# A four-layer space-time attention block with a mixture of experts: first layer's input steps and the step orders of four engines

## What was changed

The input norm of half 0 (`normal.c00`), and the moments and the norm of half 1 (`stats.c10`, `normal.c10`), leave the list of first steps on VectorE. The first now stands behind `rest.s00` of the first layer and the other two behind `rest.s01`; GpSimd's part of `stats.c10` stands behind `bias.s00`. The order lists of all four engines, for the layers and for the last layer with the expert stage, are replaced. In them the eight `glow` steps of a layer become two, and the five of the last layer none. No instruction other than those is removed or added, and no shape changes. The hunks of ScalarE are left out here; they permute its steps alone.

```diff
@@ -103,66 +103,66 @@
 
 ORDERS = {
     "PE": """
-        score.s00 glow.s00 head.t10- more.s00 lead.t10- tail.t10- mix.t10- score.s01 head.s00 more.s01 out.t10-
-        head.s01 tail.s00 lead.s00 mix.s00 lead.s01 tail.s01 mix.s01 glow.s01 glow.s02 out.s00 turn.s10
-        project.s10 glow.s03 turn.t00 fold.s10 values.t00 project.t00 score.s10 values.s10 more.s10 fold.t00
-        score.s11 more.s11 head.s10 lead.s10 score.t00 tail.s10 head.s11 mix.s10 more.t00 tail.s11 lead.s11
-        mix.s11 out.s10 head.t00 tail.t00 glow.s05 glow.s04 lead.t00 turn.t10 mix.t00 project.t10 out.t00
-        values.t10 fold.t10 score.t10 glow.s07 glow.s06 more.t10 turn.s00+ project.s00+ fold.s00+ values.s00+
+        score.s00 more.s00 head.t10- score.s01 tail.t10- lead.t10- mix.t10- head.s00 more.s01 out.t10- head.s01
+        lead.s00 tail.s00 mix.s00 tail.s01 lead.s01 mix.s01 out.s00 turn.s10 project.s10 turn.t00 values.t00
+        fold.s10 project.t00 score.s10 values.s10 more.s10 fold.t00 score.s11 glow.s03 more.s11 head.s10
+        score.t00 tail.s10 lead.s10 mix.s10 head.s11 tail.s11 lead.s11 mix.s11 more.t00 out.s10 head.t00
+        tail.t00 lead.t00 mix.t00 turn.t10 project.t10 out.t00 glow.s06 fold.t10 score.t10 more.t10 values.t10
+        turn.s00+ project.s00+ fold.s00+ values.s00+
     """,
     "DVE": """
-        soft.s00 rest.s00 divide.t10- divide.t11- soft.s01 rest.s01 out.t10- stats.f10- divide.s00 final.f10-
+        soft.s00 rest.s00 divide.t10- divide.t11- soft.s01 rest.s01 out.t10- stats.f10- final.f10- divide.s00
         stats.s10 divide.s01 normal.s10 out.s00 stats.t00 normal.t00 project.s10 project.t00 soft.s10 rest.s10
-        soft.s11 rest.s11 divide.s10 soft.t00 divide.s11 rest.t00 out.s10 stats.t10 normal.t10 divide.t00
+        soft.s11 rest.s11 soft.t00 divide.s10 divide.s11 rest.t00 out.s10 stats.t10 divide.t00 normal.t10
         divide.t01 project.t10 out.t00 stats.f00 final.f00 stats.s00+ soft.t10 normal.s00+ rest.t10 project.s00+
     """,
...
     "POOL": """
-        bias.s00 stats.f10- stats.s10 stats.t00 project.s10 bias.s10 bias.f00 project.t00 stats.t10 project.t10
-        stats.f00 stats.s00+ project.s00+ bias.f10
+        stats.f10- bias.s00 stats.s10 bias.s10 stats.t00 bias.f00 project.s10 project.t00 bias.f10 stats.t10
+        project.t10 stats.f00 stats.s00+ project.s00+
     """,
 }
 
 
 TAIL = {
     "PE": """
-        score.s00@0 head.t10-@0 more.s00@0 lead.t10-@0 tail.t10-@0 score.s01@0 mix.t10-@0 more.s01@0 out.t10-@0
-        head.s00@0 tail.s00@0 lead.s00@0 mix.s00@0 tail.s01@0 head.s01@0 glow.s04@0 lead.s01@0 mix.s01@0
-        glow.s02@0 out.s00@0 turn.s10@0 project.s10@0 turn.t00@0 fold.s10@0 project.t00@0 values.t00@0
-        score.s10@0 more.s10@0 fold.t00@0 values.s10@0 score.s11@0 head.s10@0 more.s11@0 lead.s10@0 head.s11@0
-        score.t00@0 tail.s10@0 mix.s10@0 more.t00@0 tail.s11@0 lead.s11@0 mix.s11@0 out.s10@0 glow.s00@0
-        head.t00@0 tail.t00@0 lead.t00@0 mix.t00@0 turn.t10@0 project.t10@0 out.t00@0 fold.t10@0 score.t10@0
-        more.t10@0 turn.e00@0 logits.e00@0 values.t10@0 place.e00@0 head.t10@0 lead.t10@0 tail.t10@0 mix.t10@0
-        glow.s01@0 out.t10@0 turn.e10@0 logits.e10@0 place.e10@3 glow.s03@19
+        score.s00@0 more.s00@0 head.t10-@0 lead.t10-@0 tail.t10-@0 score.s01@0 mix.t10-@0 more.s01@0 out.t10-@0
+        head.s00@0 tail.s00@0 tail.s01@0 lead.s00@0 head.s01@0 mix.s00@0 lead.s01@0 mix.s01@0 out.s00@0
+        turn.s10@0 project.s10@0 turn.t00@0 values.t00@0 fold.s10@0 project.t00@0 score.s10@0 fold.t00@0
+        more.s10@0 place.e10@3 values.s10@0 score.s11@0 more.s11@0 head.s10@0 score.t00@0 tail.s10@0 more.t00@0
+        lead.s10@0 mix.s10@0 head.s11@0 tail.s11@0 lead.s11@0 mix.s11@0 out.s10@0 head.t00@0 lead.t00@0
+        tail.t00@0 mix.t00@0 turn.t10@0 project.t10@0 out.t00@0 fold.t10@0 score.t10@0 more.t10@0 turn.e00@0
+        logits.e00@0 values.t10@0 head.t10@0 place.e00@0 tail.t10@0 lead.t10@0 mix.t10@0 out.t10@0 turn.e10@0
+        logits.e10@0
     """,
     "DVE": """
         soft.s00@0 rest.s00@0 divide.t10-@0 divide.t11-@0 soft.s01@0 rest.s01@0 out.t10-@0 stats.f10-@0
-        divide.s00@0 final.f10-@0 divide.s01@0 stats.s10@0 normal.s10@0 out.s00@0 stats.t00@0 normal.t00@0
-        project.s10@0 project.t00@0 soft.s10@0 rest.s10@0 soft.s11@0 rest.s11@0 divide.s10@0 soft.t00@0
-        divide.s11@0 rest.t00@0 out.s10@0 stats.t10@0 divide.t00@0 normal.t10@0 divide.t01@0 project.t10@0
-        out.t00@0 stats.f00@0 final.f00@0 stats.e00@0 soft.t10@0 rest.t10@0 normal.e00@0 rank.e00@0 place.e00@0
-        divide.t10@0 divide.t11@0 out.t10@0 stats.f10@0 final.f10@0 stats.e10@0 rank.e10@0 normal.e10@0
-        origin.e00@1 place.e10@3 origin.e10@24 merge.e00@47 merge.e10@47
+        final.f10-@0 divide.s00@0 stats.s10@0 divide.s01@0 normal.s10@0 out.s00@0 stats.t00@0 normal.t00@0
+        project.s10@0 project.t00@0 soft.s10@0 rest.s10@0 soft.s11@0 rest.s11@0 soft.t00@0 divide.s10@0
+        divide.s11@0 rest.t00@0 out.s10@0 stats.t10@0 origin.e10@24 divide.t00@0 normal.t10@0 divide.t01@0
+        project.t10@0 out.t00@0 stats.f00@0 origin.e00@1 merge.e00@47 final.f00@0 soft.t10@0 place.e10@3
+        stats.e00@0 rank.e00@0 normal.e00@0 rest.t10@0 place.e00@0 divide.t10@0 divide.t11@0 merge.e10@47
+        out.t10@0 stats.f10@0 final.f10@0 stats.e10@0 normal.e10@0 rank.e10@0
     """,
...
     "POOL": """
-        bias.s00@0 stats.f10-@0 stats.s10@0 stats.t00@0 project.s10@0 project.t00@0 bias.s10@0 bias.f00@0
-        stats.t10@0 project.t10@0 bias.f10@0 stats.f00@0 stats.e00@0 send.e00@0 send.e02@0 send.e01@0 send.e06@0
-        send.e03@0 send.e07@1 stats.f10@1 send.e05@1 send.e04@1 stats.e10@1 send.e10@1 send.e14@2 send.e11@2
-        send.e15@2 send.e17@3 send.e16@4 send.e13@5 send.e12@8
+        stats.f10-@0 send.e13@5 send.e05@1 bias.s00@0 stats.s10@0 send.e14@2 bias.s10@0 stats.t00@0 send.e07@1
+        bias.f00@0 project.s10@0 project.t00@0 send.e12@8 send.e11@2 stats.t10@0 stats.f10@1 send.e04@1
+        bias.f10@0 project.t10@0 stats.f00@0 stats.e00@0 stats.e10@1 send.e00@0 send.e02@0 send.e03@0 send.e01@0
+        send.e15@2 send.e17@3 send.e16@4 send.e06@0 send.e10@1
     """,
 }
 
@@ -190,14 +190,21 @@
     return [key for i in range(TICKS + 1) for key in placed[i] + [("tick", last, E, 0, i)][:TICKS - i]]
 
 
+INPUT_STEPS = {
+    ("DVE", ("rest", 0, S, 0, 0)): [("normal", 0, C, 0, 0)],
+    ("DVE", ("rest", 0, S, 0, 1)): [("stats", 0, C, 1, 0), ("normal", 0, C, 1, 0)],
+    ("POOL", ("bias", 0, S, 0, 0)): [("stats", 0, C, 1, 0)],
+}
+
+
 def all_steps(engine):
     first_steps = [
         ("glow", 0, S, 0, 9), ("stats", 0, S, 0, 0), ("stats", 0, C, 0, 0), ("normal", 0, S, 0, 0), ("turn", 0, S, 0, 0),
-        ("project", 0, S, 0, 0), ("normal", 0, C, 0, 0), ("stats", 0, C, 1, 0), ("normal", 0, C, 1, 0),
-        ("fold", 0, S, 0, 0), ("part", 0, S, 0, 0), ("values", 0, S, 0, 0),
+        ("project", 0, S, 0, 0), ("fold", 0, S, 0, 0), ("part", 0, S, 0, 0), ("values", 0, S, 0, 0),
     ]
-    return [key for key in first_steps if key[0] in TAKES[engine] and (engine, key[2]) != ("ACT", C)] + [
+    steps = [key for key in first_steps if key[0] in TAKES[engine] and (engine, key[2]) != ("ACT", C)] + [
         key for n in range(DEPTH - 1) for key in layer_steps(n, engine)] + tail_steps(engine)
+    return [key for step in steps for key in [step] + INPUT_STEPS.get((engine, step), [])]
 
 
 USES = {"project": (4, 0, 0, 0), "values": (0, 0, 0, 2), "score": (0, 1, 0, 0), "turn": (0, 0, 2, 0),
```

More of the change, by code:

```diff
@@ L119 @@
     "ACT": """
-        head.t10- soft.s00 tail.t10- head.s00 rest.s00 out.t10- soft.s01 head.s01 tail.s00 rest.s01 tail.s01
+        head.t10- soft.s00 tail.t10- head.s00 out.t10- rest.s00 soft.s01 head.s01 tail.s00 rest.s01 tail.s01
         out.s00 normal.s10 turn.s10 normal.t00 turn.t00 part.s10 values.t00 values.s10 soft.s10 part.t00
-        head.s10 rest.s10 soft.s11 tail.s10 rest.s11 head.s11 tail.s11 soft.t00 out.s10 rest.t00 head.t00
-        tail.t00 normal.t10 turn.t10 out.t00 part.t10 normal.s00+ turn.s00+ soft.t10 values.t10 part.s00+
-        values.s00+ rest.t10
+        rest.s10 head.s10 soft.s11 tail.s10 rest.s11 head.s11 tail.s11 soft.t00 out.s10 rest.t00 head.t00
+        tail.t00 normal.t10 turn.t10 out.t00 part.t10 soft.t10 normal.s00+ turn.s00+ values.t10 rest.t10
+        part.s00+ values.s00+
     """,
     "POOL": """
-        bias.s00 stats.f10- stats.s10 stats.t00 project.s10 bias.s10 bias.f00 project.t00 stats.t10 project.t10
-        stats.f00 stats.s00+ project.s00+ bias.f10
+        stats.f10- bias.s00 stats.s10 bias.s10 stats.t00 bias.f00 project.s10 project.t00 bias.f10 stats.t10
+        project.t10 stats.f00 stats.s00+ project.s00+
     """,
@@ L152 @@
+        project.t10@0 out.t00@0 stats.f00@0 origin.e00@1 merge.e00@47 final.f00@0 soft.t10@0 place.e10@3
+        stats.e00@0 rank.e00@0 normal.e00@0 rest.t10@0 place.e00@0 divide.t10@0 divide.t11@0 merge.e10@47
```

(10 more changed lines are left out.)

## What the kernel has to compute

```python
x0 = x
x = _ln_c(x)                                  # the input norm, 128 channels
for i in range(4):
    x_s = attention_64(layernorm(x))          # 8 heads of 16, rotary q and k, softmax
    x_t = attention_16(layernorm(x + x_s))    # the same over 16 frames
    x = layernorm(x_s + x_t) + x
x = x0 + x
t = layernorm(x)
probs = softmax(t @ Wr)                       # 8 experts, the best 2 are kept
x = x + sum(gate[e] * (gelu(t @ W1[e]) @ W2[e]) for e in the best two of a token)
```

## The kernel as it stood

| what | value |
|---|---|
| time, median of 3 runs | 639.52 us |
| the profiled execution: its own time, its span | 640.86 us, 639.1 us |
| busy share of the span: PE, DVE, ACT, POOL | 81%, 71%, 51%, 40% |
| mean granted TensorE clock (1 is 2.4 GHz) | 0.911 |
| granted clock, PE busy and DVE busy of 124 us, 172 to 296 us (layers) | 0.96, 106.97 us, 100.94 us |
| the same, 296 to 420 us (layers) | 0.93, 102.93 us, 95.94 us |
| granted clock of 0 to 45 us; of 420 to 560 us | 0.81; 0.80 |
| chain that ended last, by engine | PE 45%, DVE 27%, ACT 11%, issue 8%, POOL 6% |
| `glow` matmuls (L741), in matrix instructions | 256: 24 at the start, 232 in 29 steps |
| share of the chain that is L741 | 2% |

### Its profile

One profiled execution on the slowest core, in us unless ns is written; L12 is line 12 of the kernel. 1 busy time (PEld: TensorE's weight loads), 2 busy tenths in 40 slices (PEclk: granted clock), 3 DMA queues, 4 the chain that ended last, 5 costly groups with the idle time before them and its releaser, 6 DMA issues.

```text
span 639.1 us, 19975 instructions
## 1 busy us (share of the span) xinstructions
PE 515.0 (81%) x8256; PEld 443.9 (69%) x8256; DVE 452.8 (71%) x1302; ACT 324.3 (51%) x539; POOL 252.8 (40%) x199
## 2 busy tenths in 40 slices
PE   6489988888798888878888788887877736999991
PEld 5367766667677766776677677666756636999991
DVE  4866858979875889796948977784789566434444
ACT  2345864386367537836754485367543504333330
POOL 5501801441272142425503261173143470777751
PEclk9869989989997998999989898996995767999997
DMA  5000006300000100000001000000003013114314
GB/s 149 2 2 2 3 2 220 144 3 19 1 4 3 35 2 3 2 19 2 4 2 34 4 2 19 2 2 3 2 2 134 27 43 97 56 55 146 121 34 148
DMA packets 17847, 24.74 MB, mean 39 GB/s; under 512 B 2880, under 2 KB 12480, under 8 KB 17696
## 3 DMA queue, kind: packets, MB, share of 16 engines
q1 hardware_dynamic: 15264, 18.30, 9.2%
q0 software_dynamic: 2496, 5.18, 2.4%
HBM read 17.25 MB, written 9.33 MB: 42 GB/s over the span
## 4 chain that ended last, share of the span: by engine, by line
PE 45%; DVE 27%; ACT 11%; issue 8%; POOL 6%; DMA 2%; SPq 0%; DVEq 0%; ACTq 0%; POOLq 0%
PE turn L720 8%; PE score L1009 7%; PE small L1021 6%; DVE stats L1043 5%; PE small L904 3%; ACT k L651 3%; DVE rope L1164 3%; PE score L854 3%; PE score L796 3%; PE small L956 3%; POOL rstd L523 2%; PE turn L741 2%; POOL dispatched L570 2%; PE small L770 2%; PE score L860 2%
## 5 line engine op out<-in xcount | busy, mean ns | idle before, releaser
L523 POOL TENSOR_TENSOR rstd<-veps,mhalf 128x8 f32<-128x8 f32 x28 | 46.3, 1654 | 242.3 <-DVE veps L1086 224.7
L1193 DVE TENSOR_REDUCE top<-score 128x16 f32<-128x1024 f32 (+1 forms) x48 | 58.4, 1217 | 19.0 <-PE score L854 18.1
L720 PE MATMUL turn<-ident,prob 128*128 128x128 f32 x384 | 60.9, 309 | 12.9 <-ACT k L651 4.8
L720 PEld LDWEIGHTS turn<-ident,prob 128*128 128x128 f32 x384 | 48.8, 159 | 21.6 <-issue 10.1
L668 ACT ACTIVATE probT<-turn 128x512 f32<-128x512 f32 x64 | 35.8, 598 | 48.1 <-PE turn L720 48.0
L658 ACT ACTIVATE prob<-prob 128x1024 f32<-128x1024 f32 x48 | 50.0, 1057 | 19.6 <-DVE prob L1195 19.4
L1195 DVE TENSOR_TENSOR prob<-score,top 128x1024 f32<-128x1024 f32 x48 | 58.7, 1224 | 1.7
L1009 PE MATMUL score<-xT,w_now 128*128 128x128 f32 x368 | 50.6, 283 | 4.0 <-issue 2.9
L579 POOL DMA_INDIRECT answers<-y_sb,home x46 | 44.4, 966 | 21.2 <-DVE y_sb L1330 12.5
L706 ACT ACTIVATE hT<-score 128x512 f32<-128x512 f32 x46 | 27.6, 599 | 48.6 <-PE score L1009 48.5
L1009 PEld LDWEIGHTS score<-xT,w_now 128*128 128x128 f32 x368 | 46.3, 198 | 4.8 <-issue 4.4
(11 more groups left out here) (140 smaller groups left out, 1195.0 us busy)
## 6 DMA issues: line engine op xcount, KB each, us to landing
w_all<-in_w SPq DMA_DIRECT2D x2, 2048.0 KB, 14.3
dispatched<-in_slots_init SPq DMA_DIRECT2D x2, 1518.0 KB, 10.4
slots<-dispatched SPq DMA_DIRECT2D x6, 396.0 KB, 4.3
pairs<-answers SPq DMA_DIRECT2D x8, 256.0 KB, 3.8
ws<-in_w_s SPq DMA_DIRECT2D x4, 257.0 KB, 2.8
wt<-in_w_t SPq DMA_DIRECT2D x4, 257.0 KB, 2.7
vec<-in_vec_in SPq DMA_DIRECT2D x4, 256.0 KB, 3.8
out_x<-x_in SPq DMA_DIRECT2D x8, 128.0 KB, 1.9
```

The lines of the kernel that those rows point to most:

```text
L523: nc.gpsimd.tensor_tensor(rstd[:, q.nth % 4, :], veps[:, q.nth % 4, :], mhalf[:, :], ALU.pow).then_inc(rstd_ready, 1)
L720: last = nc.tensor.transpose(turn[:, u % 2, j * P:(j + 1) * P], src, ident[:, :])
L1193: nc.vector.tensor_reduce(tops, mine, AX_X, ALU.max).then_inc(top_ready, 1)
```

## A guess before measuring

No one engine was taken to bound the layers; the chain changes between TensorE and VectorE, so order decides which wait shows. Sum: 639.5 - 2 - 4 + 1 = 634.5 us, between 624 and 646 us.

## On the chip

New time over old: 1.027, so slower.

The kernel got slower: 660.42 us, median of five runs (652.56 to 663.05), against 640.94 us (638.38 to 644.68) for the kernel before beside it, a ratio of 1.027 (95% interval 1.022 to 1.032).

What follows compares the result with a forecast made beforehand.

Steps and rivals of the forecast that it cites:

- The other swaps within a layer: Reordered steps inside the layers, apart from the terms counted separately: predicted to change the time by nothing.
- First layer, 2 us won: First layer: VectorE takes the first maxima before the input norms and idles less; 2 us won, not 10.
- Dummy products, 4 us won: TensorE: 23 of 29 dummy steps go, about 8 us on the chain; half counted, 4 us, since other waits show instead.
- Last layer, 1 us lost: Last layer: two more sends, about 1.27 us each, come ahead of GpSimd's power; 1 us lost.
- The way to the other side: TensorE: without dummy products, ten more microseconds of half-clock work per layer, about 650 us; slower by over 0.5% given 0.22.

## Looking back

### Why the prediction was wrong

The prediction was 634.5 us, between 624 and 646 us: 2 us won in the first layer, 4 us by the dummy products, 1 us lost in the last layer, nothing for the other swaps. The kernel took 660.42 us, against 640.94 us before.

**The main cause.** The new order of GpSimd starts its bias additions (128x1024, 2.35 us) at the moment at which VectorE starts the shift (a small instruction that prepares a norm) or the final norm of a half. VectorE's instruction is then held until the addition ends: the shift, 0.17 us long, takes 2.31 us. With nothing but the additions put back at their old places, the changed kernel took 629.98 us instead of 660.42 us, and with nothing but the additions moved, the kernel before took 667.62 us instead of 640.35 us. With each addition cut into eight instructions at the changed place, the shift took at most 0.42 us and the kernel 645.24 us. Held were the shift and the final norm, which read two operands from SBUF, and also norm products and the small addition to the variances, which work from SBUF to SBUF. Not every instruction on SBUF is held: the moments of a norm, also from SBUF to SBUF, ran beside the same additions at their usual length (four in 0.87 us), as did the rotary products (0.67 us) and the divisions (0.42 us), which read PSUM. The Trainium skill, page "SBUF — State Buffer", says in its section "Who interferes with whom" that a VectorE instruction with two SBUF inputs contends with a GpSimd instruction that reads SBUF, and in its section "Summary: rules for kernel authors" that the second of the two to issue blocks until the first ends; the trace agrees, with 2.31 us against 0.17 us for the shift.

**Why it shows in the time.** The shift and the final norm are links of the chain from one half's norm to the next projection. In a layer of the changed kernel two shifts are held for 2.1 us each and one final norm for 2.2 us (4.35 us against 2.19 us), 6.4 us in all, and the small addition for another 0.7 us. From the shift of half 1's spatial norm in one layer to that in the next, by the profiled executions:

| from, to | before | changed | changed, additions back |
|---|---|---|---|
| start, first layer | 50.98 us | 43.92 us | 45.26 us |
| first layer, fourth layer | 357.72 us | 370.88 us | 353.09 us |
| fourth layer, end | 230.40 us | 235.90 us | 229.25 us |

In three layers the additions cost 370.88 - 353.09 = 17.8 us, 5.9 us a layer, so most of the hold shows. The two traces differ by 23.1 us (650.7 and 627.6 us) where the medians differ by 30.4 us: the traced execution of the changed kernel is its quickest, with a granted clock of 0.895, and its other four ran at 0.873 to 0.876. Where those lost their further time no trace shows.

**Point by point.**

- *"The other swaps within a layer I count as nothing."* This is the step that failed: a term put at nothing without a reason. The moves of GpSimd's four bias additions cost 27 us by themselves in the kernel before. GpSimd, busy for 40% of the span, was taken for an engine without a price; what it shares with VectorE was not looked at. The sign was in the trace before: the two input norms of eight 128x128 instructions each took 4.07 and 4.30 us, 591 ns for one in the mean, while the same form elsewhere took 340 ns. Both had GpSimd's work beside them, the first the rotary products up to 20.8 us, the second a bias addition from 27.1 us on.
- *First layer, 2 us won,* as VectorE takes the maxima ahead of the two input norms and idles less. The place was right and the size too small. The shift of the next norm starts 7.1 us earlier (50.98 to 43.92 us), and 5.7 us earlier with the additions at their old places. The estimate carried the two input norms over with their 4.07 and 4.30 us; behind the maxima, away from GpSimd's work, they took 2.13 and 2.14 us, which is 4.1 us more won.
- *Dummy products, 4 us won* by leaving out 23 steps of them. Not seen. With the removed ones put back, the changed kernel took 661.23 us, 1.033 of the kernel before, against 1.027 without them, and the intervals overlap. The granted clock was 0.893 to 0.903 with them and 0.873 to 0.895 without: the work left out and the clock given up seem to cancel. What they are worth with the additions back wasn't run.
- *Last layer, 1 us lost,* by two more sends ahead of GpSimd's power. The power came 2.5 us later behind the first send, as worked out, but that it cost time isn't shown: from the first send to the end the changed kernel took 138.0 us, 136.7 us before, and with the additions at their old places, where the power comes as late, again 136.7 us. That the changed kernel's 1.3 us comes near the forecast is chance, as far as the runs show.
- *The way to the other side: a lower clock without dummy products, about 650 us.* The time did end on that side, though for another reason, since putting the dummy products back won nothing.
- *The division of half 0 behind the final norm of half 1* was not in the sum. With that division put first again the changed kernel took 651.69 us, a ratio of 1.018 (1.012 to 1.025) that just overlaps the 1.027 (1.022 to 1.032) of the changed kernel, so what the place of the division is worth stays open. Part of the gain is the same hold, because the division can run beside an addition and the final norm can't.

The rest of the change, with the additions at their old places, gives 629.98 us, a ratio of 0.985, inside the predicted range. By the table, some 5.7 of its roughly 11 us lie in the first layer; which of the other swaps give the rest was not tried.

### What to carry to other kernels

An order of steps that is drawn up from the length of each instruction alone misses what two engines do to each other: give GpSimd's long SBUF instructions a place where VectorE reads PSUM or waits, and don't put one right behind the GpSimd step that releases VectorE's work on SBUF. In a profile, look for one VectorE group whose maximum is many times its minimum at the same shape, and see what GpSimd ran at those moments. Where such an instruction can't be moved, cutting it into shorter ones helps: here that gave back about half of the loss that moving it gave back (645.24 us, against 660.42 us uncut and 629.98 us moved).

### What the runs showed that was not expected

- The hold is recorded as busy time, not as idle time: VectorE's busy time rose by 23.7 us with the same instructions, and the idle time before the shift even fell, from 8.5 to 6.6 us. A table of busy shares reads this as more work. One view of the shift shows it, by its minimum, median and maximum in ns:

```profile
L1116 DVE SCALAR_TENSOR_TENSOR shift<-mv,rstd x18: 155/335/2315, 8.5 to 538.8; 128x8 f32<-128x8 f32 x18
```

- The long additions themselves did not pay: they took 2354 ns in the mean beside VectorE's held instructions and 2355 ns before. But the hold can fall on GpSimd too: the small addition `b_both` ahead of `bias.s00` now starts while VectorE's product of two SBUF operands (`x_nrm`) runs, and took 0.67 us in three of its four instances, 0.45 us before:

```profile
L552 POOL TENSOR_TENSOR b_both<-vec 128x128 f32<-128x128 f32 x4 | 2.5, 617 | 0.0
```

- The price hardly depended on the rest of the order: the same four moves cost 27.3 us in the old lists (640.35 to 667.62 us) and 30.4 us in the new ones (629.98 to 660.42 us).
